# Score matmuls in runs of three, and jobs on every third step, in an attention and mixture-of-experts kernel

## The chip, the cores and the metric

One core of one Trainium2 chip runs the whole program as one launch. The metric is the device time in microseconds (us) of that launch. The core has five engines that run their own instruction lists side by side and wait for each other by semaphores: TensorE (PE, matmuls), VectorE (DVE), ScalarE (ACT), GpSimd (POOL) and SyncE (SP, which here only issues transfers). Matmul results go to PSUM, eight banks of 512 fp32 values per partition, and VectorE and ScalarE read them from there.

## The reference

```python
# attention, 8 sequences of 1024 tokens, width 256, 16 heads of 16
q = rope((x @ Wq.T + bq).reshape(B, L, H, Dh)); k = rope(...); v = ...
scores = jnp.einsum('bqhd,bkhd->bhqk', q, k) / jnp.sqrt(Dh)
attn = jax.nn.softmax(scores, axis=-1)
out = jnp.einsum('bhqk,bkhd->bqhd', attn, v).reshape(B, L, D)
x = _layernorm(x + out @ Wo.T + bo)
# two groups of 32 experts, each token to its best 2, SwiGLU of width 128
logits = x2 @ router_w; top 2 of softmax(logits); sort by expert
ys = ragged_dot(silu(ragged_dot(xs, wg)) * ragged_dot(xs, wu), wd) * weight
x = _layernorm(x + (out0 * 2 + out1 * 2) / 4)
```

## The kernel before

The program has two phases. `attention_phase` does the attention, the first layer norm and the routing of all eight sequences; `expert_phase`, which the change leaves alone, does the experts.

The attention phase is one loop over *steps*. A sequence has 64 steps (`SPB`): 4 units of four heads (`UPB`), each of 16 steps (`STEPS`: two halves of the queries by eight blocks of 128 keys). There are 512 numbered steps, plus a lead-in from step -56 and a tail. Each engine runs its own loop over the same steps, so the order on each engine is fixed by the code, and semaphores that count filled and drained PSUM tiles tie the loops together.

A step t issues on TensorE four *pairs* of score matmuls. A pair is one matmul of `score` (line 694, into a tile of `ps_a`) and one of `score_t` (line 684, into a tile of `ps_b`); the first uses one half of the array's rows and the second the other, so that the two run side by side.

- `ps_a` has 2 tiles (`NAR`) of two banks. It takes the scores of step t + 26 (`LEAD`), queries on partitions, of which only each row's maximum is wanted. Two pairs in a row fill one tile; VectorE reduces it to the maximum (line 939) and so frees it. A step fills two tiles.
- `ps_b` has 3 tiles (`NBR`) of one bank. It takes the scores of step t, keys on partitions, with the maximum subtracted through two extra rows. Each pair fills one tile; ScalarE takes its exponential into `probs` (line 570) and so frees it. A step fills four tiles.
- `ps_o` accumulates the value products of eight steps. `pv(t - 2)` (line 712) issues four of these products, fp32, each into its own 32 columns of the array (they show as eight records). Before, it stands in each step between the second pair and the third. After eight of them ScalarE copies `ps_o` out (line 578), which the next value product waits for.

Behind the four pairs of a step, TensorE runs that step's *jobs*, which `schedule` lists by step. Jobs that take a `ps_b` tile and are drained by ScalarE: Q and K (a quarter of a projection each, line 625), V (line 632), T (four transposes of the normalised rows, line 642), M (the transpose of the maxima, line 648). Jobs that take a `ps_a` tile and are drained by VectorE: O (output projection, line 655), L (router logits, line 664), R (counts, line 673). Each sequence has 16 Q and K jobs, 8 V, 8 O, 4 T, 4 L, 4 M and 1 R. Before, at most one or two stand in a step and they follow each other in consecutive steps.

VectorE does in a step the two reductions, then `between(t)`, which runs pieces of *chores* (layer-norm statistics L798, top-2 L815 and L824, routing, marks, ranks), then the drains of that step's `ps_a` jobs. Each piece has a cost, and a step has room for 4 (a `bn_stats` costs 3); pieces of priority 0 run whatever the room: `split_max` (L778 and L781, 32 in all) and `upper` (L259).

SP issues the transfers in a list sorted by step; `max_row` takes the maxima from M back into the query stack, and `next_x` loads the next sequence's input.

Of the kernel before, what the change touches and what calls it, by code (L numbers as in the profile page):

```python
# [14 lines left out]
KC = L // P  # L15
# [14 lines left out]
NBR, NAR, NPR = 3, 2, 3  # L30
VW = DH + 1
PV_LAG = 2
TOP12 = -4096
EPS = 1e-5
NE, HID, NG, TOPK = 32, 128, 2, 2
# [17 lines left out]

def schedule(nb):

    b_jobs, a_jobs = {}, {}
    put = lambda jobs, t, *job: jobs.setdefault(t, []).append(job)
    for b in range(nb):
        start, end = SPB * b, SPB * (b + 1)
        for u in range(UPB):  # L60
            put(b_jobs, start + STEPS * u - 7, "M", UPB * b + u)
        for c, at in enumerate((start - 56, start - 24)):
            for q in range(QUARTERS):
                put(b_jobs, at + q, "Q", b, c, q)
                put(b_jobs, at + QUARTERS + q, "K", b, c, q)
        for i in range(KC):
            put(b_jobs, start - 7 + i, "V", b, i)
            put(a_jobs, end + 22 + i, "O", b, i)
        for i in range(KC // 2):
            put(b_jobs, end + 48 + i, "T", b, i)  # L70
            put(a_jobs, end + 50 + i, "L", b, i)
        put(a_jobs, end + 76, "R", b)
    return b_jobs, a_jobs


BLANK = 4
# [31 lines left out]

def attention_phase(nc, nb, dram, keep, cols):

    b_jobs, a_jobs = schedule(nb)
    n_steps = SPB * nb
    first = min(b_jobs)
    steps_end = n_steps + 86
    n_units = UPB * nb
    n_blank = NG * NE // BLANK

# [17 lines left out]
    with ExitStack() as ctx:  # L135
# [188 lines left out]
        def _(sp):  # L324
# [121 lines left out]
            for b in range(nb):  # L446
                for c in range(DC):
                    t = k_step(b, c)
                    turns.append((t + 1, 0, swap, (b, c, 0)))
                    turns.append((t + 3, 0, swap, (b, c, 1)))  # L450
                    turns.append((t + 13, 0, parts_out, (b, c, 0)))
                    turns.append((t + 14, 0, parts_out, (b, c, 1)))
                    for g in (2 * c, 2 * c + 1):
                        u = UPB * b + g
                        turns.append((max(t + 15, STEPS * (u - 2) + 1), 1, stack, (u,)))
                turns.append((SPB * b + 54, 4, residual, (b,)))
                turns.append((SPB * (b + 1) + 3, 4, den_in, (b,)))
                turns.append((SPB * (b + 1) + 6, 4, den_out, (b,)))
                turns.append((SPB * (b + 1) + 48, 5, x1_out, (b,)))
                if b + 1 < nb:  # L460
                    turns.append((SPB * b + 3, 6, next_x, (b + 1,)))
                    for t in range(KC):
                        turns.append((SPB * (b + 2) + 27 + LISTS * (t - 1.5), 7, stage_in, (b, t)))
            for u in range(n_units):
                turns.append((STEPS * u - 6, 2, max_row, (u,)))
                turns.append((STEPS * (u + 1) + 2, 3, o_out, (u,)))
            turns.sort(key=lambda x: (x[0], x[1]))
            for _, _, transfer, args in turns:
# [132 lines left out]
        def _(pe):  # L601
# [98 lines left out]
            def pv(t):  # L700
                u, s = divmod(t, STEPS)
                b, g = divmod(u, UPB)
                kc = s % KC
                pe.wait_ge(s_bdrain, b_no[("S", t, HEADS[-1])] + 1)
                if t % SPB == 0:
                    pe.wait_ge(s_bdrain, b_no[("V", b, KC - 1)] + 1)
                if kc == 0 and t:
                    pe.wait_ge(s_ocp, t // KC)
                v = v_sb[b % 2]
                for j in range(G):  # L710
                    at = (kc * H + g * G + j) * VW
                    ins = pe.matmul(ps_o[32 * j:32 * j + 32, :], v[:, at:at + 32], probs[t % NPR][:, j, :],  # L712
                                    start=kc == 0, stop=kc == KC - 1)
                ins.then_inc(s_pv, 1)
# [3 lines left out]
            for t in range(first, steps_end):  # L718
                ta = t + LEAD
                in_a, in_b = 0 <= ta < n_steps, 0 <= t < n_steps  # L720
                for k in range(2):
                    out = a_tile() if in_a else None
                    for kh in range(2):
                        if in_a:
                            score(ta, 1 - k, kh, out)
                        if in_b:
                            score_t(t, HEADS[2 * k + kh])
                    if k == 0 and 0 <= t - PV_LAG < n_steps:
                        pv(t - PV_LAG)
                for name, *args in b_jobs.get(t, []):  # L730
                    if name in ("Q", "K"):
                        features("QK".index(name), *args)
                    elif name == "V":
                        values(*args)
                    elif name == "T":
                        columns(*args)
                    else:
                        maxima_rows(*args)
                for name, *args in a_jobs.get(t, []):
                    if name == "O":  # L740
                        project_out(*args)
                    elif name == "L":
                        route(*args)
                    else:
                        count(*args)
# [3 lines left out]
        def _(vec):  # L749
# [39 lines left out]
            def recip(b):  # L789
                vec.wait_ge(s_den, 16 * ((2 + H) * b + 1))  # L790
                vec.reciprocal(den[:, :], den[:, :]).then_inc(s_recip, 1)
                yield 6

            def norm(b):
                at = NORM_STEPS * b
                vec.wait_ge(s_adrain, a_no[("O", b, KC - 1)] + 1)
                for i in range(KC):
                    vec.bn_stats(stats[:, i, :], y[:, i, :]).then_inc(s_norm, 1)  # L798
                    yield 3
                vec.wait_ge(s_norm, at + KC)  # L800
# [26 lines left out]
            def route(b):  # L827
                n = KC * NG
                at = ROUTE_STEPS * b
                vec.wait_ge(s_eexp, b + 1)  # L830
                vec.tensor_reduce(denom[:, :], exps[:, 0:n * NE].rearrange("p (a e) -> p a e", e=NE), AX.X, ALU.add).then_inc(s_route, 1)
                yield 6
                vec.wait_ge(s_route, at + 1)
                vec.reciprocal(denom[:, :], denom[:, :]).then_inc(s_route, 1)
                yield 1
# [11 lines left out]
            def ranks(b):  # L847
                at = RANK_STEPS * b
                vec.wait_ge(s_rank, at + 1)
                vec.wait_ge(s_adrain, a_no[("R", b)] + 1)  # L850
                vec.tensor_tensor_scan(incl[:, :], con("scan"), totals[:, :], 0.0, ALU.mult, ALU.add).then_inc(s_rank, 1)
                yield 6
# [40 lines left out]
            for b in range(nb):  # L893
                for c in range(DC):
                    if b or c:
                        chores += [(k_step(b, c) + 8, 0, split_upper(b, c, 0)), (k_step(b, c) + 11, 0, split_upper(b, c, 1))]
                end = SPB * (b + 1)
                chores += [(end + 5, 1, recip(b)), (end + 30, 2, norm(b)), (end + 55, 3, top2(b)), (end + 68, 4, route(b)),
                           (end + 72, 4, marks(b)), (end + 77, 5, ranks(b)), (end + 84, 6, ranks_of_choices(b))]
            chores.append((SPB * nb + 79, 5, spill()))  # L900

            def between(t):
                room = 4 if 0 <= t + LEAD < n_steps else 1 << 30
                while True:
                    ready = [x for x in chores if x[0] <= t and (room > 0 or x[1] == 0)]
                    if not ready:
                        break
                    chore = min(ready, key=lambda x: (x[1] != 0, x[0]))
                    cost = next(chore[2], None)
                    if cost is None:  # L910
                        chores.remove(chore)
                    else:
                        room -= cost
# [658 lines left out]
```

## Time and profile before

| | us |
|---|---|
| median of 3 runs | 2725.92 (2702.34 to 2727.46) |
| span of the profiled execution | 2747.2 |
| the 512 steps, from the first value product (132.6) to 1845.3, while the last one runs | 1712.7 |
| PE busy over the span | 2283.7 (83%) |
| DVE busy | 1877.7 (68%) |
| ACT busy | 1526.6 (56%) |
| POOL busy | 1090.0 (40%) |

The span is the time from the first to the last instruction of one profiled execution. A busy share is an average over both phases; what a change in the steps is worth is read from the time table of single steps.

### The profile page before, as it was taken

To read this page: it belongs to the slowest core of one execution; us is meant where nothing else is said; L and a number is where in the kernel's file an instruction comes from. 1 tells how busy PE (TensorE), PEld (TensorE's weight loads), DVE (VectorE), ACT (ScalarE), POOL (GpSimd) and SP (SyncE) were. 2 spreads that over 40 slices of the span, in tenths; PEclk is the share of its full clock that TensorE was granted. 3 is DMA by queue.
4 is the path that set the end of the run, shared out by engine and by line. 5 is a ranking of instruction groups with operands and counts; after the bars stand their busy time and mean duration, and the time that the engine had idled before them with its cause. 6 is when DMAs were issued, how large, how long until landed. Compare 5 with 4: busy or idle time off the path is not lost. (4 is left out here: it accounts for less than half of the span.)

```text
span 2747.2 us, 44206 instructions
## 1 busy us (share of the span) xinstructions
PE 2283.7 (83%) x12531; PEld 1149.5 (42%) x12531; DVE 1877.7 (68%) x3693; ACT 1526.6 (56%) x3206; POOL 1090.0 (40%) x963
## 2 busy tenths in 40 slices
PE   2999999999999999999999989983059998999900
PEld 1433333433433433433433333322037776777700
DVE  2988878888779778788778879512315544666766
ACT  0277777767676766766767757750013333333344
POOL 2221230343443444444335342325445554555543
PEclk7899999999999999999989989965579999999955
DMA  4423432533444444443543542223466645788782
GB/s 124 107 44 87 126 79 66 128 83 109 143 105 113 131 111 120 132 123 90 145 124 76 141 130 58 73 65 111 156 228 208 230 148 170 229 238 245 233 293 88
DMA packets 205593, 371.48 MB, mean 135 GB/s; under 512 B 31984, under 2 KB 145136, under 8 KB 201136
## 3 DMA queue, kind: packets, MB, share of 16 engines
q1 hardware_dynamic: 142864, 259.69, 34.7%
q0 software_dynamic: 27552, 75.40, 7.7%
q10 hardware_dynamic: 34944, 33.56, 4.1%
q8 instruction: 112, 1.84, 0.3%
q14 instruction: 121, 0.99, 0.1%
HBM read 206.62 MB, written 135.69 MB: 125 GB/s over the span
## 5 line engine op out<-in xcount | busy, mean ns | idle before, releaser
L939 DVE TENSOR_REDUCE maxima_sb<-ps_a 128x1 f32<-128x1024 f32 x1024 | 1227.1, 1219 | 311.8 <-PE ps_a L694 301.8
L570 ACT ACTIVATE probs_sb<-ps_b 128x512 f32<-128x512 f32 x2048 | 1093.6, 599 | 432.4 <-PE ps_b L684 425.3
L694 PE MATMUL ps_a<-k_stack_sb,q_stack_sb 48*128 48x512 f32 x2048 | 747.9, 457 | 110.9 <-DVE maxima_sb L939 66.6
L684 PE MATMUL ps_b<-q_stack_sb,k_stack_sb 50*128 50x512 f32 x2048 | 789.3, 466 | 12.7 <-issue 7.1
L694 PEld LDWEIGHTS ps_a<-k_stack_sb,q_stack_sb 48*128 48x128 f32 x2048 | 317.5, 192 | 712.3 <-DVE maxima_sb L939 379.6
L712 PE MATMUL ps_o<-probs_sb,v_sb_sb 128*32 128x512 f32 x4096 | 571.0, 631 | 12.7 <-ACT o_raw_sb L578 11.9
L1217 POOL DMA_INDIRECT y_dram<-y_rows_sb,spot_sb x318 | 304.9, 959 | 293.5 <-DVE y_rows_sb L1469 283.4
L684 PEld LDWEIGHTS ps_b<-q_stack_sb,k_stack_sb 50*128 50x128 f32 x2048 | 325.9, 190 | 111.2 <-ACT probs_sb L570 72.6
L1321 PE MATMUL ps_g<-w_gu_sb,x_cols_sb 128*128 x1272 | 357.5, 404 | 6.1 <-issue 2.9
L106 POOL DMA_INDIRECT rows_dram<-stage_sb,listed_sb x224 | 216.6, 967 | 335.9 <-PE ps_o L712 307.1
L1249 ACT ACTIVATE x_cols_sb<-ps_x 128x256 f32<-128x256 f32 x318 | 121.9, 383 | 255.9 <-issue 125.4
L1454 DVE TENSOR_TENSOR spot_sb<-x_rows_sb,spare_sb 128x1 int32<-128x1 int32 x318 | 50.7, 160 | 298.6 <-ACT gate_sb L1269 204.2
L1321 PEld LDWEIGHTS ps_g<-w_gu_sb,x_cols_sb 128*128 128x128 f32 x1272 | 219.2, 192 | 59.0 <-issue 29.6
L238 POOL TENSOR_TENSOR feat_qk_sb<-feat_qk_sb,trig_sb 128x1024 f32<-128x1024 f32 x30 | 71.2, 2374 | 354.9 <-DMA swapped_sb<-feat_qk_sb 267.2
L1269 ACT ACTIVATE gate_sb<-ps_g 128x128 f32<-128x128 f32 x318 | 88.2, 277 | 217.8 <-PE ps_g L1321 165.1
L1339 PE MATMUL ps_y<-w_d_sb,hidden_t_sb 128*128 x636 | 192.7, 385 | 0.0
L1310 PE MATMUL ps_x<-consts_sb,x_rows_sb 128*128 128x128 f32 x636 | 124.1, 278 | 62.8 <-DMA x_rows_sb<-rows_dram 62.8
L712 PEld LDWEIGHTS ps_o<-probs_sb,v_sb_sb 128*32 128x32 f32 x4096 | 83.0, 110 | 184.7 <-ACT probs_sb L570 62.9
L1469 DVE COPY y_rows_sb<-ps_y 128x256 f32<-128x256 f32 x318 | 132.0, 415 | 5.4 <-remote 3.1
L1310 PEld LDWEIGHTS ps_x<-consts_sb,x_rows_sb 128*128 128x128 f32 x636 | 90.3, 143 | 98.1 <-DMA x_rows_sb<-rows_dram 65.9
L540 ACT ACTIVATE feat_qk_sb<-ps_b,bias_sb 128x256 f32<-128x256 f32 x128 | 60.6, 474 | 86.6 <-PE ps_b L625 84.4
L1339 PEld LDWEIGHTS ps_y<-w_d_sb,hidden_t_sb 128*128 128x128 f32 x636 | 97.0, 193 | 25.1 <-issue 1.5
(158 smaller groups left out, 2071.2 us busy)
## 6 DMA issues: line engine op xcount, KB each, us to landing
x_rows_sb<-rows_dram SPq DMA_DIRECT2D x318, 128.5 KB
swapped_sb<-feat_qk_sb SPq DMA_DIRECT2D x64, 256.0 KB
parts_dram<-parts_q_sb SPq DMA_DIRECT2D x16, 1024.0 KB
parts_dram<-parts_k_sb SPq DMA_DIRECT2D x16, 1024.0 KB
q_stack_sb<-parts_dram SPq DMA_DIRECT2D x64, 256.0 KB
k_stack_sb<-parts_dram SPq DMA_DIRECT2D x64, 256.0 KB
w_gu_sb<-w_gu SPq DMA_DIRECT2D x8, 2048.0 KB, 20.2
back_sb<-y_dram ACTq DMA_DIRECT2D x64, 256.0 KB
```

The lines of the kernel that those rows point to most:

```text
L106: return pool.indirect_dma_start(dram["rows"][g], bass.IndirectOffsetOnAxis(ap=index, axis=0), source, None)
L570: act.activation(probs[t % NPR][:, j, :], src[:, :], ACT.Exp, scale=float(DH) ** -0.5).then_inc(s_bdrain, 1)
L684: pe.matmul(out[:, :], k_stack[u % NSTK][lo:lo + XROWS, jj, kc * P:(kc + 1) * P].bitcast(F32R), q_stack[u % NSTK][lo:lo + XROWS, jj, qh * ...
L694: ins = pe.matmul(out[:, kh, :], q_stack[u % NSTK][lo:lo + ROWS, jj, qt * P:(qt + 1) * P].bitcast(F32R), k_stack[u % NSTK][lo:lo + ROWS, j ...
L712: ins = pe.matmul(ps_o[32 * j:32 * j + 32, :], v[:, at:at + 32], probs[t % NPR][:, j, :], start=kc == 0, stop=kc == KC - 1)
L939: vec.tensor_reduce(maxima[u % 2][:, 1 - k, i:i + 1], src[:, :, :].rearrange("p a q -> p (a q)"), AX.X, ALU.max).then_inc(s_adrain, 1)
L1217: pool.indirect_dma_start(dram["y"][n // NT], bass.IndirectOffsetOnAxis(ap=spot[n % NSP][:, :], axis=0), y_rows[n % NY][:, :], None).then_ ...
L1249: act.activation(x_cols[n % NXT][:, :, :], ps_x[n % 2][:, 0:DC, :], ACT.Copy).then_inc(s_xc, 1)
L1310: ins = pe.transpose(ps_x[n % 2][:, dc, :], x_rows[n % NXG][:, dc * P:(dc + 1) * P], con("ident"))
L1321: ins = pe.matmul(ps_g[n % 2][:, 0:2 * HID], x_cols[n % NXT][:, dc, :], w_gu[g][:, bass.ds(e * (DC * 2 * HID) + dc * 2 * HID, 2 * HID)], s ...
L1339: pe.matmul(ps_y[n % 2][:, 0:D], hidden_t[n % 2][:, :], w_d[:, bass.ds(e * D + down_at(g), D)], start=True, stop=True).then_inc(s_down, 1)
L1469: vec.tensor_copy(y_rows[m % NY][:, :], ps_y[m % 2][:, 0:D]).then_inc(s_yr, 1)
```

## The change

`schedule` gets a new placement. Jobs stand only in steps with t % 3 == 2 (`JOB_AT`), two of the large ones in one step (each takes 2 of a room of 4), T and L four in one step. Each job gets an earliest and a latest step and takes the first such step with room. M stands in the next such step at or after the old one. The value products move from a fixed place to one that turns with t % 3, so that three pairs stand between one and the next; between the last of step t % 3 == 2 and the first of the next step stand six pairs, with the jobs in their middle. VectorE's chores get a room of 12, less 2 for each `ps_a` job, in steps with t % 3 == 2, and none in the others; priority 0 still runs anywhere.

```diff
+GROUP, JOB_AT, JOB_ROOM, CHORE_ROOM = 3, 2, 4, 12
...
+    def put(jobs, earliest, latest, load, *job):
+        t = earliest + (JOB_AT - earliest) % GROUP
+        while t <= latest and room.get(t, JOB_ROOM) < load:
+            t += GROUP
+        assert t <= latest, (job, earliest, latest)
+        room[t] = room.get(t, JOB_ROOM) - load
+        jobs.setdefault(t, []).append(job)
+        return t
...
-                    if k == 0 and 0 <= t - PV_LAG < n_steps:
-                        pv(t - PV_LAG)
+                        if 2 * k + kh == GROUP - 1 - t % GROUP and 0 <= t - PV_LAG < n_steps:
+                            pv(t - PV_LAG)
...
-                turns.append((STEPS * u - 6, 2, max_row, (u,)))
+                turns.append((STEPS * u - 6 + (JOB_AT - STEPS * u + 7) % GROUP, 2, max_row, (u,)))
...
-                room = 4 if 0 <= t + LEAD < n_steps else 1 << 30
+                if not 0 <= t + LEAD < n_steps:
+                    room = 1 << 30
+                else:
+                    room = CHORE_ROOM - 2 * len(a_jobs.get(t, [])) if t % GROUP == JOB_AT else 0
```

`norm`, `top2`, `ranks` and `next_x` now start one step after the job that they need, wherever that job was put. In the 512 steps there are 170 steps that may hold jobs. By the schedule 84 of them hold Q, K or V jobs (81 of these two, some with an M), 34 hold O or R, 7 hold four T, 7 four L, 6 an M alone and 32 nothing. Before, 271 of the 512 steps hold jobs, 90 of them one or two on `ps_a` and 181 only on `ps_b`.

On TensorE, in the middle of the program, before: one value product (`ps_o`), four pairs, and the next value product. The number behind `ps_a` and `ps_b` is the tile.

```order
L712 MATMUL ps_o<-probs0_sb,v_sb0_sb 32x512 x4
L694 MATMUL ps_a0<-k_stack1_sb,q_stack1_sb 128x512
L684 MATMUL ps_b2<-q_stack0_sb,k_stack0_sb 128x512
L694 MATMUL ps_a0<-k_stack1_sb,q_stack1_sb 128x512
L684 MATMUL ps_b0<-q_stack0_sb,k_stack0_sb 128x512
L694 MATMUL ps_a1<-k_stack2_sb,q_stack2_sb 128x512
L684 MATMUL ps_b1<-q_stack0_sb,k_stack0_sb 128x512
L694 MATMUL ps_a1<-k_stack2_sb,q_stack2_sb 128x512
L684 MATMUL ps_b2<-q_stack0_sb,k_stack0_sb 128x512
L712 MATMUL ps_o<-probs1_sb,v_sb0_sb 32x512 x4
```

After: the last of one run of three pairs, a value product, the next run of three, the next value product, and the first pair behind it.

```order
L718 MATMUL ps_a0<-k_stack0_sb,q_stack0_sb 128x512
L708 MATMUL ps_b0<-q_stack1_sb,k_stack1_sb 128x512
L736 MATMUL ps_o<-probs2_sb,v_sb1_sb 32x512 x4
L718 MATMUL ps_a1<-k_stack0_sb,q_stack0_sb 128x512
L708 MATMUL ps_b1<-q_stack1_sb,k_stack1_sb 128x512
L718 MATMUL ps_a1<-k_stack0_sb,q_stack0_sb 128x512
L708 MATMUL ps_b2<-q_stack1_sb,k_stack1_sb 128x512
L718 MATMUL ps_a0<-k_stack0_sb,q_stack0_sb 128x512
L708 MATMUL ps_b0<-q_stack1_sb,k_stack1_sb 128x512
L736 MATMUL ps_o<-probs0_sb,v_sb1_sb 32x512 x4
L718 MATMUL ps_a0<-k_stack0_sb,q_stack0_sb 128x512
L708 MATMUL ps_b1<-q_stack1_sb,k_stack1_sb 128x512
```

Before, each value product stands between two filled `ps_a` tiles and four pairs follow each other. After, the second value product here stands between the two pairs of tile `ps_a0`; the first still stands between two tiles. In a cycle of three steps two of the three value products stand inside a `ps_a` tile.

On VectorE, in a stretch of layer-norm statistics, before: reductions of `ps_a` two by two with two statistics behind each two.

```order
L939 TENSOR_REDUCE maxima1_sb<-ps_a1 128x1
L939 TENSOR_REDUCE maxima1_sb<-ps_a0 128x1
L798 BN_STATS stats_sb<-y_sb 128x6 x2
L939 TENSOR_REDUCE maxima1_sb<-ps_a1 128x1
L939 TENSOR_REDUCE maxima1_sb<-ps_a0 128x1
L798 BN_STATS stats_sb<-y_sb 128x6 x2
```

After, the same work of the same sequence:

```order
L822 BN_STATS stats_sb<-y_sb 128x6 x4
L967 TENSOR_REDUCE maxima1_sb<-ps_a0 128x1
L967 TENSOR_REDUCE maxima1_sb<-ps_a1 128x1
L967 TENSOR_REDUCE maxima1_sb<-ps_a0 128x1
L967 TENSOR_REDUCE maxima1_sb<-ps_a1 128x1
L967 TENSOR_REDUCE maxima1_sb<-ps_a0 128x1
L967 TENSOR_REDUCE maxima1_sb<-ps_a1 128x1
L822 BN_STATS stats_sb<-y_sb 128x6 x4
```

Four statistics now stand behind six reductions, in the steps that also hold the jobs, and none between the others.

## Rows read from the trace of the kernel before

**Rows 1.** Time table, TensorE: start us, us, engine, line, out<-in, count; first and last value products.

```profile
132.64 1.07 PE L712 MATMUL ps_o<-probs_sb,v_sb_sb 128*32 128x512 f32 x8
...
1843.50 2.79 PE L712 MATMUL ps_o<-probs_sb,v_sb_sb 128*32 128x512 f32 x12
```

**Rows 2.** Busy us (instructions) over the steps: span, then PE, PEld, DVE, ACT, POOL busy us (instructions).

```profile
132.60:1845.30 1712.70, 1603.79 (x9357) 637.99 (x9355) 1335.61 (x1763) 1231.06 (x2392) 615.63 (x448) 0.96 0.40 105
```

**Rows 3.** Who waited for whom within the steps: us in total, times, longest.

```profile
PEld ps_a L694 <- DVE maxima_sb L939: 350.5, 480, 4.8
...
DVE maxima_sb L939 <- PE ps_a L694: 277.4, 517, 3.1
```

**Rows 4.** Time table of one step without a job.

```profile
1077.19 0.39 PE L694 MATMUL ps_a<-k_stack_sb,q_stack_sb 48*128 48x512 f32 x1
...
1077.51 1.06 PE L712 MATMUL ps_o<-probs_sb,v_sb_sb 128*32 128x512 f32 x8
1077.62 1.23 DVE L939 TENSOR_REDUCE maxima_sb<-ps_a 128x1 f32<-128x1024 f32 x1 [0.49 <-PE ps_a L694]
1078.51 0.50 PE L694 MATMUL ps_a<-k_stack_sb,q_stack_sb 48*128 48x512 f32 x1
...
1078.85 0.39 PE L694 MATMUL ps_a<-k_stack_sb,q_stack_sb 48*128 48x512 f32 x1
...
1079.05 2.07 ACT L570 ACTIVATE probs_sb<-ps_b 128x512 f32<-128x512 f32 x4 [0.57 <-PE ps_b L684]
1079.08 0.39 PE L694 MATMUL ps_a<-k_stack_sb,q_stack_sb 48*128 48x512 f32 x1
...
1079.70 0.49 PE L684 MATMUL ps_b<-q_stack_sb,k_stack_sb 50*128 50x512 f32 x1
1080.12 1.06 PE L712 MATMUL ps_o<-probs_sb,v_sb_sb 128*32 128x512 f32 x8
```

**Rows 5.** Time table, the step behind it: TensorE waits for the first reduction.

```profile
1081.08 2.34 DVE L939 TENSOR_REDUCE maxima_sb<-ps_a 128x1 f32<-128x1024 f32 x2
...
1082.34 0.49 PE L694 MATMUL ps_a<-k_stack_sb,q_stack_sb 48*128 48x512 f32 x1 [0.49 <-DVE maxima_sb L939]
```

**Rows 6.** Time table of a step with a Q job.

```profile
1002.06 1.06 PE L712 MATMUL ps_o<-probs_sb,v_sb_sb 128*32 128x512 f32 x8
...
1003.72 1.13 PE L625 MATMUL ps_b<-x_t_sb,w_q_sb 128*128 128x256 f32 x4
...
1004.89 0.47 ACT L540 ACTIVATE feat_qk_sb<-ps_b,bias_sb 128x256 f32<-128x256 f32 x1 [0.21 <-PE ps_b L625]
...
1005.44 1.07 PE L712 MATMUL ps_o<-probs_sb,v_sb_sb 128*32 128x512 f32 x8
```

**Rows 7.** Time table of a step with an O job.

```profile
1066.39 1.06 PE L712 MATMUL ps_o<-probs_sb,v_sb_sb 128*32 128x512 f32 x8
...
1068.05 1.13 PE L655 MATMUL ps_a<-w_o_sb,o_feat_sb 128*128 128x256 f32 x4
...
1069.43 0.50 PE L694 MATMUL ps_a<-k_stack_sb,q_stack_sb 48*128 48x512 f32 x1 [0.26 <-DVE maxima_sb L939]
...
1070.10 1.07 PE L712 MATMUL ps_o<-probs_sb,v_sb_sb 128*32 128x512 f32 x8
```

**Rows 8.** Time table: a value product that waits for ScalarE's copy of ps_o.

```profile
1089.17 1.07 PE L712 MATMUL ps_o<-probs_sb,v_sb_sb 128*32 128x512 f32 x8 [0.26 <-ACT o_raw_sb L578]
```

**Rows 9.** Time table: one long step.

```profile
720.62 2.31 DVE L778 TENSOR_SCALAR max_parts_sb<-maxima_sb 128x32 int32<-128x32 int32 x1
...
726.42 0.79 PE L694 MATMUL ps_a<-k_stack_sb,q_stack_sb 48*128 48x512 f32 x1 [4.37 <-DVE maxima_sb L939]
```

**Rows 10.** Groups by line: count | busy us, mean ns | idle before, releaser.

```profile
L664 PE MATMUL ps_a<-router_sb,parts_q_sb 128*128 128x64 f32 x256 | 35.8, 286 | 8.1 <-DVE logits_sb L765 8.1
...
L642 PE MATMUL ps_b<-consts_sb,y_sb 128*128 128x128 f32 x128 | 21.8, 299 | 10.8 <-ACT y_sb L593 10.8
...
L778 DVE TENSOR_SCALAR max_parts_sb<-maxima_sb 128x32 int32<-128x32 int32 x32 | 20.0, 624 | 0.0
```

More of the change, by code:

```diff
@@ L54, in schedule @@
 def schedule(nb):
[L56 to L72, printed above, removed]
@@ L73, in schedule @@
-    return b_jobs, a_jobs
+    b_jobs, a_jobs, room = {}, {}, {}
+    def put(jobs, earliest, latest, load, *job):
[6 more added lines that the diff above has]
+        return t
+    at = {}
+    for b in range(-1, nb):
+        start, end = SPB * (b + 1), SPB * (b + 2)
+        nxt = b + 1
+        if nxt < nb:
+            for c, lo in enumerate((start - 62, start - 29)):
+                for q in range(QUARTERS):
+                    at["Q", nxt, c, q] = put(b_jobs, lo, start - 16 - 32 * (1 - c), 2, "Q", nxt, c, q)
+                for q in range(QUARTERS):
+                    at["K", nxt, c, q] = put(b_jobs, lo, start - 16 - 32 * (1 - c), 2, "K", nxt, c, q)
+        if b >= 0:
+            end = SPB * (b + 1)
+            for i in range(KC):
+                at["O", b, i] = put(a_jobs, end + 17, end + 40, 2, "O", b, i)
+        if nxt < nb:
+            for i in range(KC):
+                at["V", nxt, i] = put(b_jobs, start - 36 if nxt else start - 20, start, 2, "V", nxt, i)
+        if b >= 0:
+            for i in range(KC // 2):
+                at["T", b, i] = put(b_jobs, end + 47, end + 60, 1, "T", b, i)
+            for i in range(KC // 2):
+                at["L", b, i] = put(a_jobs, at["T", b, i] + 1, end + 62, 1, "L", b, i)
+            at["R", b] = put(a_jobs, end + 76, end + 90, 1, "R", b)
@@ L76 @@
+    for u in range(UPB * nb):
+        t = STEPS * u - 7
+        t += (JOB_AT - t) % GROUP
+        b_jobs.setdefault(t, []).append(("M", u))
+    return b_jobs, a_jobs, at
 BLANK = 4
@@ L109, in attention_phase @@
 def attention_phase(nc, nb, dram, keep, cols):
-    b_jobs, a_jobs = schedule(nb)
+    b_jobs, a_jobs, job_at = schedule(nb)
     n_steps = SPB * nb
     first = min(b_jobs)
-    steps_end = n_steps + 86
+    steps_end = n_steps + 90
     n_units = UPB * nb
@@ L460, in _ @@
                 if b + 1 < nb:
-                    turns.append((SPB * b + 3, 6, next_x, (b + 1,)))
+                    turns.append((max(job_at["K", b, 1, QUARTERS - 1], job_at["V", b, KC - 1]) + 1, 6, next_x, (b + 1,)))
                     for t in range(KC):
@@ L897, in _ @@
                 end = SPB * (b + 1)
-                chores += [(end + 5, 1, recip(b)), (end + 30, 2, norm(b)), (end + 55, 3, top2(b)), (end + 68, 4, route(b)),
-                           (end + 72, 4, marks(b)), (end + 77, 5, ranks(b)), (end + 84, 6, ranks_of_choices(b))]
-            chores.append((SPB * nb + 79, 5, spill()))
+                chores += [(end + 5, 1, recip(b)), (job_at["O", b, KC - 1] + 1, 2, norm(b)),
+                           (job_at["L", b, KC // 2 - 1] + 1, 3, top2(b)), (end + 68, 4, route(b)),
+                           (end + 72, 4, marks(b)), (job_at["R", b] + 1, 5, ranks(b)), (job_at["R", b] + 8, 6, ranks_of_choices(b))]
+            chores.append((job_at["R", nb - 1] + 2, 5, spill()))
             def between(t):
-                room = 4 if 0 <= t + LEAD < n_steps else 1 << 30
+                if not 0 <= t + LEAD < n_steps:
+                    room = 1 << 30
+                else:
+                    room = CHORE_ROOM - 2 * len(a_jobs.get(t, [])) if t % GROUP == JOB_AT else 0
                 while True:
```

## The prediction

> **What bounds the kernel now.** First the time table of the value products: there is one per step, 4096 records for 512 steps, the first at 132.64 and the last in the row at 1843.50 [rows 1]. The change touches this stretch; the busy table gives it 1712.7 us, so 3.34 us a step, with PE busy 1604, DVE 1336 and ACT 1231 [rows 2]. No engine is full. The view of waits says what the gaps are: TensorE's weight load for `ps_a` waits 350 us for VectorE's reductions, and VectorE waits 277 us for `ps_a` to be filled [rows 3]. Two engines that wait for each other are bound by a ring of two tiles, so the question is how each order walks round the rings. The rest of the program (131 us of lead-in, and all after 1845) has no step with both kinds of scores and counts as unchanged.
>
> The constants, from the time tables of single steps:
> - value product to next pair 1.00 (1077.51 to 1078.51); pair to next pair 0.34, then 0.23 inside a run (1078.51, 1078.85, 1079.08); last pair to value product 0.32 (1077.19 to 1077.51), or 0.42 if that pair had to wait first (1079.70 to 1080.12) [rows 4];
> - closing pair of a tile to its reduction 0.43 (1077.19 to 1077.62) [rows 4]. A pair that starts after a switch or a wait lasts 0.50 and not 0.39, so a tile closed by one takes 0.54;
> - two reductions in a row take 2.34 and one 1.23, so they start 1.11 apart; a reduction's start to the pair that refills its tile is 1.26 (1081.08 to 1082.34) [rows 4, 5];
> - exponential 0.54 after its pair (1078.51 to 1079.05), four of them 2.07, so about 0.49 apart; start to refill 0.65 (1079.05 to 1079.70) [rows 4].
>
> **Before, by these.** A step without a job takes 2.61 (1077.51 to 1080.12). Its fourth pair is held by the three tiles of `ps_b`: at 1079.70, where 1079.08 + 0.23 would have done [rows 4]. A step with a Q job takes 3.38: value product 1.00, two runs of two pairs 0.66 each, which leaves 1.06 for the job; nothing waits [rows 6]. A step with an O job takes 3.71, as the next pair waits for VectorE [rows 7]. With the schedule's counts: 241 x 2.61 + 181 x 3.38 + 90 x 3.71 = 629 + 612 + 334 = 1575. Of the 1712.7 that leaves 137. Some 52 of it is 17 steps of over 5 us, each less 3.3, by the starts of the value products; in the one shown `split_max` takes 2.31 us instead of 0.62 and TensorE waits 4.37 [rows 9, 10]. The other 85 are VectorE's chores, the M jobs and the copies of `ps_o`.
>
> **Part 1: runs of three and a turning value product.** This removes the `ps_b` wait. What comes late next is `ps_a`: in two of three places the value product now stands inside a tile. Number the pairs of three steps 1 to 12, value products behind 3, 6 and 9. From pair 4, which closes a split tile, at 0: reduction at 0.54, the next one 1.11 later at 1.65, its tile refilled at 2.91. That is pair 9, the first half of a split tile, after a wait; value product 0.43 later at 3.34, pair 10 at 4.34. VectorE sits idle before pair 10 meanwhile, since that tile lacks its half. Pair 10 stands as pair 4 did, and without jobs the second half takes 4.34 too (pair 3 waits for the reduction of 11 and 12). Three plain steps take 8.68, not 7.83.
>
> **Part 2: jobs in pairs.** With two Q, K or V jobs, from pair 10 at 0: pair 12 at 0.56, first job at 1.19 (tile of pair 10: 0.54 + 0.65), two jobs of 1.06 to 3.31, three pairs to 3.87. The third needs the tile of the second job, whose drain starts 1.17 after that job (1003.72 to 1004.89) and takes 0.47 [rows 6]: 2.25 + 1.17 + 0.47 + 0.06 = 3.95. Value product 4.27, next pair 5.27. A cycle is 4.34 + 5.27 = 9.61; before, two such steps and a plain one were 9.37.
> With two O jobs: the first waits for the reduction at 0.54 (to 1.80), the second for the next (to 2.91), end 3.97, three pairs 4.53, value product 4.87, next pair 5.87, cycle 10.2; before 10.03.
> Four T jobs: one is four transposes, 21.8 / 32 = 0.68 [rows 10]. First at 1.19, end 3.9 to 4.0, last tile drained 4.7, pair 6.0, cycle 10.4. Four L jobs: 35.8 / 32 = 1.12 each [rows 10], ring of two, chores of 4 before each drain: 1.80, 2.91, 4.0, 5.1, end 6.2, cycle 12.4.
> Sum: 38 x 8.68 + 84 x 9.61 + 34 x 10.2 + 7 x 10.4 + 7 x 12.4 = 330 + 807 + 347 + 73 + 87 = 1644, and 6 for two odd steps: 1650. That is 75 over the 1575.
>
> **Part 3: chores.** Behind a pair of Q, K or V jobs VectorE is idle from about 2.9 to 4.1, so 12 units hide there. What is left of the 85: M jobs 25 x 0.4 = 10 behind others; chores in slots without a job, some 16 x 0.6 = 10; the urgent ones, `split_max` and `upper`, which in one step of three sit on the chain from pair 4 to 9: about 20 of 0.75 to 1.0, 18. The copy of `ps_o` stands in ScalarE's list behind the fourth exponential, and the next value product now comes up to one pair sooner behind it: late by 0.8 in a third of 64 cases, by 0.3 in another third, 24 (before 0.26 [rows 8]). Together 62, a gain of 23. If that cover by the jobs were not there, the gain would be nothing. The 52 of long steps I keep: their cause, a slow piece of VectorE, is not moved.
>
> SP's list: `max_row` goes up to two steps later, five steps (16 us) before its use; `next_x` goes behind the last V job, eight steps before the next Q. Costs nothing while those five steps stand; a missed one would cost what it is late, 32 times.
>
> **Sum.** +75 - 23 = +52, rounded to 54 for the tail, where the four L no longer overlap the four T. The execution profiled has a span of 2747, so 2801 by it; it lies 21 above the median of the runs, from which I count: 2726 + 54 = 2780.
>
> **The rivals.**
> *Faster, because runs set the pace.* A run of n pairs costs TensorE 0.20 + 0.23 n (two: 0.66 [rows 6]). Runs fall from 512 + 271 to 512 + 138, 133 x 0.20 = 27 us, and if the whole 85 of chores, M and copies hid too, 112: about 2640. For it: PE has the largest busy time [rows 2]. Against it: the 350 us of waits [rows 3]. It decides at the half cycle from pair 4 to 10: 341 of them; at 4.34 - 54/341 = 4.18 nothing is left of the loss, below it the change gains.
> The Trainium skill, TensorEngine Tiling (Key Properties), says that a change of tiling mode drains the engine, which fits the 0.34 against 0.23 here and speaks for this rival. The same page (PSUM Bottleneck) says that tiling speeds up TensorE but not the evacuation of PSUM, which speaks for mine.
> *No change.* The chain holds, but the chores before cost more than I give them and hide wholly: +75 - 85 = -10, with the copies paid +14: 2715 to 2740. For it: the 85 is only a remainder.
> *Much slower.* Chores of 12 units in a row delay the O and L drains, and the slow `split_max` falls on the tighter chain: 34 + 7 slots x 1 and a third of 32 x 2: +60 more, about 2840.
> That the value products do not move is excluded by the order shown.
>
> **How the numbers follow.** Within 1% is what a measurement here can tell from no change. My forecast 0.58, much slower 0.08, no change 0.20, faster 0.14. The forecast alone spans 2755 to 2815 (the half cycle by 0.1 is 34 us). The range reaches to 2700, which takes in no change and leaves out faster, and to 2830. Slower by over 1% (above 2753) 0.66, within 1% 0.20, faster 0.14.
>
> **What would show it.** In the profile after, reductions in front of a split tile that wait about 1 us for TensorE, twice in three steps; value products 4.3 us apart over one and a half plain steps; the fourth `ps_b` pair's wait gone; VectorE's wait for `ps_a` well above 277 us. Cycles with two Q jobs of 9.6. I am wrong if pair 9 starts with no wait, if chores cost more before than 85, or if a Q cycle is near 8.7, TensorE's own work.

## The result

The changed kernel takes 2794.13 us (median of 4 runs, 2787.15 to 2801.37); the kernel before, in the same comparison, 2726.69 (2702.34 to 2753.73). The ratio is 1.030, 95% interval 1.025 to 1.036: the change makes the kernel 3% slower. Later comparisons put the kernel before at 2717 to 2724, with single executions from 2681 to 2757. Medians here take in every execution, while the ratios and their intervals leave out those over 1.5% above the fastest of their kernel, so that the two can differ by up to 1%.

Where the time went, by the starts of the first and the last value product in each profile (the kernel before was profiled a second time, as `e0_before_again`, since its first profile lay above its median):

| us | before [rows 1] | before again | after |
|---|---|---|---|
| span | 2747.2 | 2731.8 | 2787.3 |
| lead-in, to the first value product | 132.6 | 139.4 | 151.8 |
| 512 steps, first to last start | 1711.7 | 1698.6 | 1743.5 |
| the rest | 902.9 | 893.8 | 892.0 |

So two stretches are longer: the steps by 32 to 45 us, and the lead-in by 12 to 19. The experts' phase is not. The first profile of before was long partly in its own rest.

The busy table of the changed kernel, over its steps; columns as in [rows 2]:

```profile
151.80:1896.80 1745.00, 1548.82 (x9353) 655.34 (x9357) 1328.42 (x1763) 1228.56 (x2393) 612.42 (x448) 0.96 0.39 102
```

PE busy fell from 1604 to 1549 us in a stretch that grew: TensorE is idle for longer. The waits, in the same stretch, answer to [rows 3]:

```profile
PEld ps_a L718 <- DVE maxima_sb L967: 342.2, 445, 3.9
DVE maxima_sb L967 <- PE ps_a L718: 314.0, 419, 2.3
```

VectorE waits 314 us for a filled `ps_a` tile, 277 before and 251 in the second profile of before. The waits are fewer (419 for 517) and each is longer. The wait of TensorE's weight load for the reductions did not grow (342 for 350). The time table of a cycle, from the value product behind pair 3 (1281.07) to the one behind pair 9 (1285.44) and on:

```profile
1281.07 1.07 PE L736 MATMUL ps_o<-probs_sb,v_sb_sb 128*32 128x512 f32 x8
...
1282.07 0.50 PE L718 MATMUL ps_a<-k_stack_sb,q_stack_sb 48*128 48x512 f32 x1
...
1282.61 3.49 DVE L967 TENSOR_REDUCE maxima_sb<-ps_a 128x1 f32<-128x1024 f32 x3 [0.89 <-PE ps_a L718]
...
1282.98 1.07 PE L736 MATMUL ps_o<-probs_sb,v_sb_sb 128*32 128x512 f32 x8
...
1285.02 0.49 PE L718 MATMUL ps_a<-k_stack_sb,q_stack_sb 48*128 48x512 f32 x1 [0.31 <-DVE maxima_sb L967]
...
1285.44 1.06 PE L736 MATMUL ps_o<-probs_sb,v_sb_sb 128*32 128x512 f32 x8
1286.44 0.49 PE L718 MATMUL ps_a<-k_stack_sb,q_stack_sb 48*128 48x512 f32 x1
...
1286.97 2.36 DVE L967 TENSOR_REDUCE maxima_sb<-ps_a 128x1 f32<-128x1024 f32 x2 [0.88 <-PE ps_a L718]
```

Read it as the chain. Pair 4 starts at 1282.07 and closes a split tile; VectorE, idle for 0.89 us for lack of it, reduces from 1282.61. Pair 9 waits for the second of those reductions and starts at 1285.02, the value product 0.42 later, and pair 10, which closes the next split tile, at 1286.44. That is 4.37 us from pair 4 to pair 10, and VectorE has again been idle for 0.88 in front of it. Before, one and a half steps like the one in [rows 4] are 3.9.

A cycle with two Q jobs, its second half:

```profile
1362.27 2.35 DVE L967 TENSOR_REDUCE maxima_sb<-ps_a 128x1 f32<-128x1024 f32 x2 [0.88 <-PE ps_a L718]
...
1362.95 1.99 PE L649 MATMUL ps_b<-x_t_sb,w_q_sb 128*128 128x256 f32 x8 [0.25 <-ACT probs_sb L594]
...
1365.94 0.64 PE L736 MATMUL ps_o<-probs_sb,v_sb_sb 128*32 128x512 f32 x4
```

The first job waits 0.25 for the exponential that frees its tile; the cycle runs from 1356.37 to 1365.94, 9.57 us.

The lead-in. First the changed kernel, VectorE's and TensorE's rows:

```profile
62.61 2.36 DVE L967 TENSOR_REDUCE maxima_sb<-ps_a 128x1 f32<-128x1024 f32 x2 [0.18 <-PE ps_a L718]
...
63.63 3.78 PE L649 MATMUL ps_b<-x_t_sb,w_q_sb 128*128 128x256 f32 x8
...
68.60 2.35 DVE L967 TENSOR_REDUCE maxima_sb<-ps_a 128x1 f32<-128x1024 f32 x2 [3.64 <-PE ps_a L718]
```

A pair of jobs takes 3.78 us here, at a granted clock of 0.50, which is 1.2 GHz. Two full tiles last VectorE 2.36, and it stands idle for 3.64. There are seven such places, the others with 2.8 to 3.6. All seven pairs of jobs take 3.72 to 3.78, while in the first profile of before single jobs take 1.13 each from 72.20 us on. Behind a single job, in the kernel before, it was idle for 1.93 at the same place, and four reductions followed in a row:

```profile
69.13 4.62 DVE L939 TENSOR_REDUCE maxima_sb<-ps_a 128x1 f32<-128x1024 f32 x4 [1.93 <-PE ps_a L694]
```

### The profile page after: what moved, and what is told of

It reads as the page before. It is cut to its first block and busy times, and to the rows that moved or that the text cites. A ratio compares the mean times of both kernels' runs of the same rounds, so it can differ in the third digit from the quotient of the medians.

```text
span 2787.3 us, 44198 instructions
## 1 busy us (share of the span) xinstructions
PE 2237.6 (80%) x12523; PEld 1177.1 (42%) x12531; DVE 1871.3 (67%) x3693; ACT 1524.1 (55%) x3206; POOL 1087.2 (39%) x963
## 5 line engine op out<-in xcount | busy, mean ns | idle before, releaser
L967 DVE TENSOR_REDUCE maxima_sb<-ps_a 128x1 f32<-128x1024 f32 x1024 | 1208.6, 1218 | 357.9 <-PE ps_a L718 356.9
L708 PE MATMUL ps_b<-q_stack_sb,k_stack_sb 50*128 50x512 f32 x2048 | 757.0, 462 | 2.7 <-ACT probs_sb L594 2.4
L718 PEld LDWEIGHTS ps_a<-k_stack_sb,q_stack_sb 48*128 48x128 f32 x2048 | 343.7, 195 | 757.9 <-DVE maxima_sb L967 382.4
L708 PEld LDWEIGHTS ps_b<-q_stack_sb,k_stack_sb 50*128 50x128 f32 x2048 | 340.7, 191 | 70.3 <-ACT probs_sb L594 45.6
```

Of the source, the lines that this page charges most:

```text
L708: pe.matmul(out[:, :], k_stack[u % NSTK][lo:lo + XROWS, jj, kc * P:(kc + 1) * P].bitcast(F32R), q_stack[u % NSTK][lo:lo + XROWS, jj, qh * ...
L718: ins = pe.matmul(out[:, kh, :], q_stack[u % NSTK][lo:lo + ROWS, jj, qt * P:(qt + 1) * P].bitcast(F32R), k_stack[u % NSTK][lo:lo + ROWS, j ...
L967: vec.tensor_reduce(maxima[u % 2][:, 1 - k, i:i + 1], src[:, :, :].rearrange("p a q -> p (a q)"), AX.X, ALU.max).then_inc(s_adrain, 1)
```

## The experiments

Each kernel was compared with the kernel before on the same chip. Medians in us.

| kernel | this | before there | ratio (95%) |
|---|---|---|---|
| `e1_pv_back` | 2759.1 | 2721.8 | 1.015 (1.009 to 1.021) |
| `e2_pv_turn` | 2845.9 | 2721.8 | 1.046 (1.040 to 1.052) |
| `e3_lead_in` | 2781.6 | 2721.8 | 1.023 (1.017 to 1.029) |
| `e0_before_again` | 2727.7 | 2721.8 | 0.993 (0.985 to 1.001) |
| `h_before` | 2648.1 | 2724.0 | 0.974 (0.958 to 0.990) |
| `h_after` | 2622.3 | 2724.0 | 0.967 (0.957 to 0.977) |
| `e4_chores` | 2743.1 | 2724.0 | 1.012 (0.995 to 1.029) |
| `e5_room` | 2717.2 | 2724.0 | 1.003 (0.996 to 1.010) |
| `f_chores_back` | 2821.5 | 2718.1 | 1.038 (1.029 to 1.048) |
| `g_before` | 2708.7 | 2718.1 | 1.000 (0.995 to 1.006) |
| `g_after` | 2650.9 | 2718.1 | 0.975 (0.966 to 0.984) |
| `g_turn` | 2722.5 | 2717.2 | 1.007 (0.998 to 1.016) |

**The value product put back, the rest as changed.**

```diff
-                        if 2 * k + kh == GROUP - 1 - t % GROUP and 0 <= t - PV_LAG < n_steps:
-                            pv(t - PV_LAG)
+                    if k == 0 and 0 <= t - PV_LAG < n_steps:
+                        pv(t - PV_LAG)
```

> The changed kernel with one part undone: the value product stands behind the second pair of every step, as before; jobs, chores and lead-in stay changed. Theory (split ps_a tile): the 38 three-step cycles without large jobs fall from 8.68 to 7.83 us, the others hardly, and copies of ps_o cost 14 less: some 50 us faster than the changed kernel, about 2745, still above the kernel before by the lead-in's 19. The half from value product to the third behind it has no reduction that waits for the second pair of its tile. Rival (the jobs and chores in bunches are what costs): within 15 us of the changed kernel, about 2790.

35 us faster than the changed kernel, in the steps 29 (1714.8 for 1743.5). The direction is that of the split tile, the size smaller than the 50 expected. A cycle here is three steps, taken as the difference of the starts of their value products and grouped by the jobs in them. Cycles without large jobs went from a median of 9.52 to 8.77, which is 0.75; those with two Q jobs from 9.58 to 9.48. Against the kernel before as it was measured here the change costs 72 us, so about half of that is the place of the value product. The other half (37 us) is left with the bunches; the profiles put some 10 of it in the lead-in (first value product at 149.0 for 139.4 in `e0_before_again`) and 3 to 16 in the steps (1714.8 for 1711.7 and 1698.6).

**The turning value product alone.**

```diff
-                    if k == 0 and 0 <= t - PV_LAG < n_steps:
-                        pv(t - PV_LAG)
+                        if 2 * k + kh == 2 - t % 3 and 0 <= t - PV_LAG < n_steps:
+                            pv(t - PV_LAG)
```

> The kernel before with one part of the change: only the place of the value product turns with the step (behind pair 3, 2, 1). Jobs and chores as before. Theory: steps without a job lose 0.28 us each where they follow each other, 241 x 0.28 = 68, less where jobs hide it: 2760 to 2795. Lead-in as before (first value product near 132.6). Rival (bunches cost): same as before, 2726 within 15.

124 us slower than before, far above the range of 2760 to 2795, and 52 slower than the whole change. Cycles without a job went from 8.48 to 9.5, which is 0.34 a step for the 0.28 expected, or 81 us in 241 steps. I had taken that loss for the only one. Those with jobs lose too: with two V jobs 10.02 (in `e0_before_again`) to 10.67, with three O jobs 11.1 to 11.8. The steps of the two profiles of before were 1711.7 and 1698.6; here they are 1812.6. VectorE's wait for a tile, over the steps of this kernel:

```profile
DVE maxima_sb L939 <- PE ps_a L694: 391.1, 513, 2.2
```

391 us, against 277 before and 314 in the changed kernel. A single job stands at the end of every step that has one, so it can also fall behind a tile that is split, and lengthen the chain instead of hiding in it. So I read it from the cycles; it was not taken apart. The two parts of the change depend on each other: the turn costs 124 with the old jobs and 35 with the bunches. The cycles show a part of why: the changed kernel has 39 of them without a large job and this one 60, and a cycle with two Q or K jobs in a bunch loses 0.10 by the turn, where one with three single ones loses 0.26 (10.41 to 10.67).

**The lead-in.** The first sequence's jobs one in a step, Q and K at the steps of before, V from step -16 on (before, from -7).

```diff
+        if nxt == 0:
+            for c, lo in enumerate((-56, -24)):
+                for q in range(QUARTERS):
+                    b_jobs.setdefault(lo + q, []).append(("Q", 0, c, q))
+                    b_jobs.setdefault(lo + QUARTERS + q, []).append(("K", 0, c, q))
...
+            for i in range(KC):
+                b_jobs.setdefault(i - 16, []).append(("V", 0, i))
```

> The changed kernel, but the jobs of the first sequence stand one in a step in the lead-in (Q and K at their old steps, V at steps -16 to -9) and not in pairs. The first value product came at 151.8 us in the changed kernel and at 132.6 before. Theory: pairs of jobs at the low clock (3.78 us a pair, 1.8 alone) cannot hide behind two reductions of 1.23 us; one can. First value product at 133 to 136, time 16 to 19 us below the changed kernel, about 2777. Rival (the later M or another load is what is late): first value product stays near 150.

13 us faster than the changed kernel by the medians (2781.6 for 2794.1; the intervals of the two ratios overlap a little). The first value product came at 145.4 and not at 133 to 136. VectorE's waits of 2.8 to 3.6 us are gone, but in the profile the lead-in is only 6.4 us shorter (145.4 for 151.8). What also differs is the clock: from 58 to 130 us its granted clock was 0.50 on average, the low level of 1.2 GHz throughout, and in the first profile of before 0.75. These are the same stretch in the two:

```profile
58.00:130.00 72.00, 68.74 (x155) 36.92 (x155) 52.40 (x47) 7.13 (x17) 16.37 (x7) 0.50 0.26 64
```

```profile
58.00:130.00 72.00, 65.42 (x179) 32.23 (x179) 63.79 (x58) 8.81 (x20) 18.70 (x8) 0.75 0.32 78
```

(The first is `e3_lead_in`, the second the kernel before.) With the unchanged lead-in the first value product came at 132.6, 138.9, 139.4, 139.6 and 145.9 us in five profiles, at a granted clock of 0.75, 0.57, 0.57, 0.57 and 0.50 there. With the bunches it came at 151.8, 149.8 and 149.0, at 0.62, 0.65 and 0.66. So the bunches cost the lead-in about 11 us on average (150.2 for 139.3), and 19 was the luck of one profile.

**The kernel before again.**

> The kernel before once more, unchanged, for a second profile. The profiled execution of before had a span 21 us above the median of its runs. Either the excess lies in the steps (then the second profile has steps near 1700 and not 1712), or in the experts' phase (steps 1712 again, the rest near 885 and not 903).

The steps were 1698.6 and the rest 893.8: the excess of the first profile stood in both. Of the 13 us in the steps 11 stand in long ones: 17 steps of over 5 us hold 52 us beyond 3.3 each in the first profile, 14 hold 41 in the second.

**Half the reduction, in both kernels.** This takes work away from VectorE alone.

```diff
-src[:, :, :].rearrange("p a q -> p (a q)"), AX.X,
+src[:, 0, :], AX.X,
```

> The kernel before with the reduction of ps_a over the first 512 of its 1024 keys only (left out: the second half of each row's maximum). It halves VectorE's work on each tile: about 0.68 us for 1.23 by the line through 0.41 us for 256 elements and 1.23 for 1024. Theory (before is bound by ps_b's three tiles in steps without a job, by TensorE in steps with one): those steps stay at 2.61 and 3.38, O steps fall from 3.71 to 3.4, chores stop costing: 2722 - 28 - about 40 = 2650. Rival (VectorE sets the pace before, too): steps near 2.1, 2550 or less.

> The changed kernel with the same halved reduction. Theory: the chain pair 4, reduction, reduction, pair 9, value product, pair 10 falls from 4.34 to 3.25 us and TensorE's own 3.78 takes over; a cycle without jobs becomes 3.78 + 3.59 (three tiles of ps_b) = 7.4, below 7.83 before; with two Q jobs 9.05, below 9.37. So the sign turns: 30 to 60 us faster than the halved kernel before, about 2610, although it is 72 slower with the whole reduction. Rival (the turning value product or the bunches cost by TensorE's switches, the copy of ps_o or transfers): still 50 or more slower than the halved kernel before.

Both hold: 2648 for 2650, and 2622 for about 2610. The changed order is 72 us slower with a reduction of 1.23 us and 26 faster with one of 0.69. That the loss is gone is clear. The gain is small beside the spread: no run of one kernel lies among those of the other (2628.2 to 2672.4, and 2617.7 to 2624.2), but the intervals of the two ratios overlap. The profiles say the same with more room: the steps are 1624.9 in the halved kernel before and 1591.5 in the halved changed one, and its lead-in is again longer, 132.5 for 119.2. A cost in TensorE's switches, the copy of `ps_o` or the transfers would have stayed. The half cycle that was 4.37, in the halved changed kernel:

```profile
704.48 1.07 PE L736 MATMUL ps_o<-probs_sb,v_sb_sb 128*32 128x512 f32 x8
...
706.37 1.06 PE L736 MATMUL ps_o<-probs_sb,v_sb_sb 128*32 128x512 f32 x8
...
708.27 1.06 PE L736 MATMUL ps_o<-probs_sb,v_sb_sb 128*32 128x512 f32 x8
```

1.89 and 1.90: value product 1.00, three pairs and 0.32, with no wait. That is 3.79 for 3.78 worked out.

**VectorE's chores.** First the change's rule for them in the kernel before, then a room of 8 in the kernel before where a job hides it, then the old rule in the changed kernel.

```diff
-                room = 4 if 0 <= t + LEAD < n_steps else 1 << 30
+                room = (12 - 2 * len(a_jobs.get(t, [])) if t % 3 == 2 else 0) if 0 <= t + LEAD < n_steps else 1 << 30
```

> The kernel before with only the change's rule for VectorE's chores (room 12 in every third step, none between). Jobs and value products as before. Theory of the prediction: chores gained only because jobs of 2.1 us in the same steps hid them; jobs before stand anywhere, so two in three bunches of 1.6 us meet a step with a slack of 0.4 (no job) or 1.0 (a job): no gain, 2722 to 2745. Rival (spread chores are what costs 85 us before): 2650 to 2700.

```diff
-                room = 4 if 0 <= t + LEAD < n_steps else 1 << 30
+                room = (8 if any(j[0] in "QKV" for j in b_jobs.get(t, [])) else 4) if 0 <= t + LEAD < n_steps else 1 << 30
```

> The kernel before with a chore room of 8 and not 4 in steps that hold a Q, K or V job. Such a step takes 3.38 us by TensorE and VectorE needs 2.34 of them for reductions, so 1.0 us of chores fits; 8 units are about 1.1. Chores then leave steps without a job earlier. Theory: 10 to 25 us faster than before, about 2705. Rival (chores cost little before): no difference within 10.

```diff
-                    room = CHORE_ROOM - 2 * len(a_jobs.get(t, [])) if t % GROUP == JOB_AT else 0
+                room = 4 if 0 <= t + LEAD < n_steps else 1 << 30
```

> The changed kernel with one part undone: VectorE's chores have room for 4 in every step again. Theory: in the changed order one step of three has VectorE on the chain from pair 4 to pair 9, so a chore of 0.5 us there costs itself, while behind two jobs it is free: 10 to 35 us slower than the changed kernel, 2805 to 2830. Rival (a bunch of 12 costs more than it hides): faster than the changed kernel, 2770.

In the kernel before the rule gives nothing (1.012, the interval reaches from 0.995 to 1.029), which speaks against spread chores as the cost of 85 us. The room of 8 was a miss: 7 us below in the medians, but 1.003 by the ratio (0.996 to 1.010), where 10 to 25 us faster was expected; its rival, no difference within 10, fits. In the changed kernel the old rule costs 27 us by the medians (2821.5 for 2794.1), inside the 10 to 35 expected; by the ratios it is some 22, and their intervals overlap, while the steps in the profile are 36 longer (1779.6). So far as these three runs show it, the rule gains only together with the bunches of jobs.

**One-bank tiles.** `ps_a` as four tiles of one bank; every score matmul fills its own tile and is reduced alone, and a maximum over the two halves is added once per unit. All results are computed. In the changed kernel, the lead-in is that of `e3_lead_in`.

```diff
-NBR, NAR, NPR = 3, 2, 3
+NBR, NAR, NPR = 3, 4, 3
...
-                    out = a_tile() if in_a else None
                     for kh in range(2):
                         if in_a:
-                            score(ta, 1 - k, kh, out)
+                            score(ta, 1 - k, kh, a_tile())
...
-                        src = arrived()
-                        vec.tensor_reduce(maxima[u % 2][:, 1 - k, i:i + 1], src[:, :, :].rearrange("p a q -> p (a q)"), AX.X,
-                                          ALU.max).then_inc(s_adrain, 1)
+                        for kh in range(2):
+                            src = arrived()
+                            vec.tensor_reduce(half_max[u % 2][:, kh, 1 - k, i:i + 1], src[:, :], AX.X,
+                                              ALU.max).then_inc(s_adrain, 1)
```

> The changed kernel (with the lead-in jobs one in a step, as in e3) in which ps_a is four tiles of one bank and not two of two: each score matmul fills its own tile and is reduced by itself (0.69 us alone, 0.60 in a row by the halved kernel; two take about 1.2, as one whole reduction in a row took 1.11), and one more maximum per unit puts the halves together. No value product can stand inside a tile. All work is done. Theory: the chain through the split tile is gone, VectorE needs about 2.4 us a step, cycles without jobs 7.4 to 7.8 us, with two Q jobs near 9.1: 2640 to 2690, faster than the kernel before. Rival (the halved reductions were fast because VectorE had half the work): no faster than the changed kernel, 2780 or more, as the work grows by some 8%.

> The kernel before with the same four one-bank tiles of ps_a and nothing else. Theory: its steps without a job are held by ps_b's three tiles, those with one by TensorE, so the tiles of ps_a give nothing there, O steps gain some 0.3 of 3.71, and VectorE's work grows by 0.2 us a step: 2710 to 2750. Rival (finer tiles alone are the gain): as fast as the changed kernel with them.

> The kernel before with four one-bank tiles of ps_a and the turning value product, jobs and chores as before. It tells what the bunches give once no tile can be split. Theory: runs of jobs, one in a step, keep TensorE's 3.38 us a step and 133 more runs of pairs than with the bunches (27 us); steps without a job gain 0.1 each: 2675 to 2710, between the kernel before and the changed one with such tiles (2651). Rival (the bunches give nothing, the turning value product all): 2650 to 2660.

The changed order with such tiles takes 2650.9 us, 2.5% less than the kernel before and 5.1% less than the change as it was made. The lead-in of `e3_lead_in` is a part of that difference of 143 us, worth 13 in its own run; the other 130 or so are the tiles. It is the fastest kernel here that does all the work. The rival, that the halved kernels were fast for lack of work, falls. The busy tables from 200 to 1800 us, the changed kernel first and `g_after` second:

```profile
200.00:1800.00 1600.00, 1417.65 (x8613) 606.65 (x8617) 1267.72 (x1635) 1118.36 (x2179) 575.02 (x412) 0.97 0.41 106
```

```profile
200.00:1800.00 1600.00, 1456.92 (x8980) 641.88 (x8986) 1359.67 (x2685) 1168.56 (x2291) 608.68 (x454) 0.96 0.42 111
```

VectorE is busy for 1360 us and not for 1268, and the kernel is faster: what went is its waiting. One cycle of it, without jobs:

```profile
941.27 1.06 PE L745 MATMUL ps_o<-probs_sb,v_sb_sb 128*32 128x512 f32 x8
941.47 7.84 DVE L980 TENSOR_REDUCE half_max_sb<-ps_a 128x1 f32<-128x512 f32 x13
...
943.23 1.06 PE L745 MATMUL ps_o<-probs_sb,v_sb_sb 128*32 128x512 f32 x8
...
945.12 1.06 PE L745 MATMUL ps_o<-probs_sb,v_sb_sb 128*32 128x512 f32 x8
...
948.89 0.64 PE L745 MATMUL ps_o<-probs_sb,v_sb_sb 128*32 128x512 f32 x4
```

Thirteen reductions follow each other without a gap, 0.60 us apart; there was one gap of 0.9 us per half cycle before. The three steps take 7.62 us, and VectorE is now what bounds this cycle. Its wait for `ps_a`, from 200 to 1800 us (in the changed kernel 297.5 there):

```profile
DVE half_max_sb L980 <- PE ps_a L728: 119.8, 152, 1.9
```

The same tiles in the kernel before do nothing (ratio 1.000), as expected. Four one-bank tiles change two things at once: no tile can be split, and the ring has four places. No run here separates them. The third of these runs was a miss. With the turning value product and one-bank tiles but the old jobs I expected 2675 to 2710 and measured 2722.5, the time of before. So with tiles that cannot be split the bunches of jobs, with the chores behind them, are worth 72 us and not the 40 I had put there. In the profiles 62 of it stand in the steps (1693.8 and 1632.1) and 3 in the lead-in, whose jobs stand one in a step in both. The medians of cycles show where: three steps with one Q or K job each take 10.64 in `g_turn` and three without a job 8.32, while three with two such jobs in a bunch take 9.11 in `g_after`. For 24 jobs in 36 steps that is 8 x 10.64 + 4 x 8.32 = 118.4 against 12 x 9.11 = 109.3, so 9 us a sequence by this estimate and 63 for seven. Only a part of it can be the 133 runs of pairs that fall away (27 us worked out, and not isolated by a run); the rest was not taken apart.

## Why the prediction was right, and where it was off

**What bounds it: confirmed.** It is the ring of two `ps_a` tiles between TensorE and VectorE. With VectorE's piece halved the loss was gone, and with one-bank tiles the changed order was 2.5% faster than the kernel before.

**Part 1, the split tile.** The half cycle was worked out as 4.34 and measured as 4.37, with the reduction that waits, the wait of pair 9 and the 0.42 behind it where the prediction had them. In 111 half cycles with neither a copy nor an urgent chore the median is 4.37. A whole cycle without large jobs was worked out as 8.68 and has a median of 9.52; before, 7.83 and 8.48. The loss by the split tile is 0.85 by the first numbers of each and 0.75 by `e1_pv_back`. What the cycles hold beyond the chain (0.84 and 0.65) is chores, M jobs and copies, which the sum carried apart.

**Part 2, the bunches.** Two Q jobs 9.61, measured 9.57; four T jobs 10.4 and 10.45 (median); four L jobs 12.4 and 12.35. Two O jobs were put at 10.2 and have a median of 10.71; their own half has a median of 6.05, and I had 5.87.

**Part 3, chores and copies.** The gain from chores has the right sign, but the 27 measured and the 23 given are not the same thing: mine is what was left after 24 us for the copies of `ps_o` and 10 for M jobs. That they are close is luck in part. The copy of `ps_o` was put at 0.3 and 0.8 late: half cycles where it stands between the first two value products have a median of 4.69, which is 0.32 over 4.37, and where it stands between the second and the third 5.42, which is 1.05. The last is under-sized: behind the value product pair 9 waits too, and its tile's reduction with it. 21 cases of 0.25 make 5 us.

**The step that failed: "counts as unchanged", of the lead-in.** I worked out the costs of paired jobs from steps at 2.4 GHz with both kinds of scores, and skipped the 26 steps that have only one kind, at 1.2 GHz, where two jobs take 3.78 us. That was about 11 us, by the averages of three and five profiles, and the larger part of what the forecast (+54) lacks to the measured +67.

**The forecast and the time.** 2780 was forecast, 2794 measured, in the range 2700 to 2830, on the side (above 2753) that had 0.66. The faster rival decided at a half cycle of 4.18; it was 4.37. That threshold, and the 34 us for 0.1, counted 341 half cycles of this kind. By the schedule there are 170 first halves and 38 second ones without large jobs, which makes 4.34 - 54/208 = 4.08 and 21 us; 4.37 is above that too. The sum of that rival was off as well: 2726 less 112 is 2614, not 2640. The drain that the Trainium skill (TensorEngine Tiling, Key Properties) states at a change of tiling mode is not refuted by this, but what a new run of pairs costs was not isolated by any run. PE busy does not measure it: it fell by 55 us over the steps of the changed kernel, but in `e1_pv_back`, which has as many runs of pairs, it is 1623.6, above the 1603.8 of before.

**Right for less than I thought.** That the turn of the value product costs was right, but put alone into the kernel before it costs 124 us, where I had at most 68, and in the bunched order 35. The forecast came out near the time since it worked out the combined cycles. Had I summed the two parts as separate edits, I would have missed.

## What to carry to other kernels

Where two engines pass tiles over a ring of two, draw the fill of each tile into the order of the filling engine. Here a value product of 1 us between the two halves of one tile left the other engine idle for 0.89 us, while between two tiles it was idle for 0.49 [rows 4]. Finer tiles removed the loss for 6% more work on VectorE (1409 us busy in the steps of `g_after`, 1328 in those of the changed kernel). A regrouping that matches one ring (three tiles of `ps_b`, runs of three) must be walked through the other ring too, and through the lead-in, where the same jobs have no cover.

## What the runs showed of the hardware

- A maximum over 1024 values takes 1.23 us alone and 1.11 in a row, one over 512 takes 0.69 and 0.60. Two short ones in a row cost 8% more than a long one, so splitting this reduction by PSUM bank costs little.
- The granted clock of the lead-in differs between executions of the same code: 0.75, 0.57, 0.57, 0.57 and 0.50 from 58 to 130 us, with the first value product from 132.6 to 145.9. TensorE was busy for 65 to 68 of these 72 us each time. What sets it was not found.
- The first operation of `split_max` (L778) takes 2.31 us in the long step of [rows 9], and the mean is 0.62. GpSimd's and VectorE's rows of the kernel before at that place:

```profile
720.52 2.36 POOL L238 TENSOR_TENSOR feat_qk_sb<-feat_qk_sb,trig_sb 128x1024 f32<-128x1024 f32 x1 [8.23 <-DMA swapped_sb<-feat_qk_sb]
...
722.85 2.33 POOL L239 TENSOR_TENSOR swapped_sb<-swapped_sb,trig_sb 128x1024 f32<-128x1024 f32 x1
722.96 2.27 DVE L781 TENSOR_TENSOR max_parts_sb<-maxima_sb,max_parts_sb 128x32 f32<-128x32 f32 x1
```

  GpSimd's first operation ends at 722.88 and VectorE's at 722.93, the second ones at 725.18 and 725.23, though VectorE has only 32 values per partition to work on. The small operation ends when the large one does. The same trace shows it again and again: 14 of the 64 operations L778 and L781 begin when such a GpSimd operation (TENSOR_TENSOR, over 2 us) has been running for over 0.05 us. They take 0.63 to 2.31 us, and all 14 end 0.04 to 0.05 us behind it, whatever time was left to it; of the other 50 none takes over 0.2. In the changed kernel 10 of 64 do the same. The reductions of `ps_a` are not held: 113 of them ran wholly inside such an operation and took 1.22 us like the rest. The Trainium skill (SBUF — State Buffer, SBUF: two separate sides) says that the two engines share a pair of ports which one holds for a whole instruction while the other blocks. These rows agree. No run here moved the one away from the other, so what the long steps would gain by it is not shown.
